# Attention scores in fp32 on four row groups of TensorE, in place of stacks of bf16 parts

**Trace summary.** How to read it: one execution, slowest core, us unless ns; L and a number is a source line. 1 busy time by engine, 2 the same in 40 slices (tenths; PEclk the granted TensorE clock), 3 DMA queues, 4 the chain that set the end, 5 groups by cost and what they waited for, 6 DMA issues and landing times.

```text
span 4120.6 us, 53725 instructions
## 1 busy us (share of the span) xinstructions
PE 3320.5 (81%) x16472; PEld 1735.2 (42%) x16472; DVE 2531.7 (61%) x5579; ACT 1717.0 (42%) x2723; POOL 685.7 (17%) x767
## 2 busy tenths in 40 slices
PE   7888888888899997788787887886787778678677
PEld 4343343433555555334343343363255236325423
DVE  6646666467222223666646666458947966985795
ACT  3434534455111121453435534435634643663462
POOL 2100111011000001011100111014412421441341
PEclk8898888988899998899899898988997999899899
DMA  2000000000200001000000000110000000000000
GB/s 85 6 1 1 6 1 6 1 1 1 99 0 5 5 8 68 1 6 1 6 1 1 6 1 1 54 42 1 1 12 1 1 1 12 1 1 12 1 1 6
DMA packets 13055, 47.66 MB, mean 12 GB/s; under 512 B 1376, under 2 KB 7776, under 8 KB 11104
## 3 DMA queue, kind: packets, MB, share of 16 engines
q1 hardware_dynamic: 12768, 44.10, 2.9%
HBM read 42.00 MB, written 2.10 MB: 11 GB/s over the span
## 4 chain that ended last, share of the span: by engine, by line
PE 54%; DVE 27%; issue 9%; ACT 5%; POOL 1%; DVEq 1%; DMA 1%; ACTq 0%; SPq 0%; POOLq 0%; another core or an unknown queue 0%
DVE nmax L1193 5%; PE A L950 5%; PE T L915 4%; DVE tmp L1230 4%; DVE tmp L1263 4%; PE T L738 3%; DVE top L1258 3%; PE S L764 3%; PE A L678 3%; PE A L908 3%; ACT stk L501 3%; PE O L774 3%; PE A L901 3%; PE A L774 3%; PE A L738 2%
## 5 line engine op out<-in xcount | busy, mean ns | idle before, releaser
L530 ACT ACTIVATE pT<-S 128x512 f32<-128x512 f32 x1024 | 549.8, 601 | 454.2 <-PE S L764 451.6
L501 ACT ACTIVATE stk<-T 96x1024 bf16<-96x1024 bf16 x288 | 276.1, 1034 | 385.2 <-PE T L696 385.2
L1193 DVE TENSOR_REDUCE nmax<-T 128x1 f32<-128x512 f32 x512 | 351.1, 686 | 135.0 <-PE T L738 125.2
L864 PE MATMUL T<-ident,pn 128*128 128x128 f32 x1344 | 232.9, 300 | 199.1 <-ACT pT L346 179.5
L764 PE MATMUL S<-stk 98*128 98x512 bf16 x1024 | 373.4, 390 | 21.0 <-ACT pT L530 20.9
L448 POOL TENSOR_TENSOR pn<-probs 128x512 f32<-128x512 f32 x256 | 324.6, 1268 | 393.0 <-ACT probs L557 393.0
L1193 DVE TENSOR_REDUCE nmax<-A 128x1 f32<-128x512 f32 x512 | 348.5, 681 | 3.9 <-PE A L738 1.5
L416 POOL TENSOR_SCALAR rstd<-mv 128x4 f32<-128x4 f32 x48 | 11.0, 230 | 1976.6 <-DVE mv L1082 1976.6
L696 PE MATMUL T<-identh,qk_tok 128*96 128x128 bf16 x2304 | 180.3, 233 | 130.7 <-ACT stk L501 85.1
L557 ACT ACTIVATE probs<-tmp,nmax 128x512 f32<-128x512 f32 x256 | 184.7, 722 | 231.5 <-DVE tmp L1230 231.5
L864 PEld LDWEIGHTS T<-ident,pn 128*128 128x128 f32 x1344 | 152.5, 148 | 297.0 <-ACT pT L346 265.3
(11 more groups left out here) (200 smaller groups left out, 6110.9 us busy)
## 6 DMA issues: line engine op xcount, KB each, us to landing
W<-in_w SPq DMA_DIRECT2D x4, 2048.0 KB, 12.9
cx<-in_ctxT SPq DMA_DIRECT2D x12, 512.0 KB, 4.2
W<-in_w SPq DMA_DIRECT2D x1, 4358.0 KB, 14.7
W<-in_w SPq DMA_DIRECT2D x1, 3328.0 KB, 16.6
stk<-in_pw SPq DMA_DIRECT2D x2, 1536.0 KB, 6.4
W<-in_w SPq DMA_DIRECT2D x1, 3072.0 KB, 13.6
stk<-in_pw SPq DMA_DIRECT2D x1, 2304.0 KB, 8.8
x_all<-in_x SPq DMA_DIRECT2D x4, 512.0 KB, 14.4
```

The costliest lines, as they stand in the source:

```text
L501: act.activation(qkst[0:STACK, h:h + 8, t * P:(t + 1) * P], STB[j][0:STACK, :].rearrange("p (h n) -> p h n", h=8), ACT.Copy).then_inc(stac ...
L530: act.activation(hT[:, i % 8, :], S[i % NS][:, :], ACT.Exp).then_inc(exp_ready.handle, 1)
L864: x = pe.transpose(T[j % 2][:, k * P:(k + 1) * P], pn[:, j % 3, k * P:(k + 1) * P], ident[:, :])
L1193: dve.tensor_reduce(nmax[:, m:m + 1], first[i % 2][:, :], AX.X, ALU.max, negate=True).then_inc(max_ready.handle, 1)
```

**Starting point.**

| | before |
|---|---|
| time, median of 3 runs | 4120.77 us |
| profiled execution: time, span | 4122.38 us, 4120.6 us |
| TensorE matmul busy | 3320.5 us (81%) |
| VectorE busy | 2531.7 us (61%) |
| ScalarE busy | 1717.0 us (42%) |
| GpSimd busy | 685.7 us (17%) |
| mean granted TensorE clock | 0.907 |
| chain of waits, share of the span | TensorE 54%, VectorE 27%, issue 9%, ScalarE 5% |

**Task.**

```python
def _attn(q, k, v):
    scale = 1.0 / math.sqrt(HEAD_DIM)
    scores = jnp.einsum('bqhd,bkhd->bhqk', q, k) * scale
    w = jax.nn.softmax(scores, axis=-1)
    out = jnp.einsum('bhqk,bkhd->bqhd', w, v)
...
q = _rope(q.reshape(B, L, N_HEADS, HEAD_DIM))
k = _rope(k.reshape(B, L, N_HEADS, HEAD_DIM))
...
sa = _attn(q, k, v) @ sa_out_w.T
```

**Change tried.** q and k are now projected with channels on the partitions and 512 tokens in a row, in fp32. A projection result holds 128 channels, eight heads; ScalarE writes it out twice, each time with a 0/1 mask by partition, so that each group of 32 rows holds one live head of 16 channels beside 16 rows of zeros. Each score is a single fp32 matmul over 32 rows, and the four heads of a step lie on four row groups. The 16 spare rows carry the maximum: after a transposition, VectorE adds the negative maxima into the spare rows of q, against rows of ones in k. For rope, TensorE multiplies by a permutation and VectorE and GpSimd do the rest. Only the first half of q and k is staged ahead of a soft attention; v and the second half are computed within its first five steps. The first scores have three PSUM banks in place of two. In the loop, the second score of a step's tile r and the first score that follows it are both on row group r. The factor 1/4 moves into the exponential. The final store is issued by GpSimd.

```diff
 # TensorE
-                            for k in range(KC):
-                                x = mm(A[t % 2][:, o:o + C], src[:, k, tok], w(L, name + sfx, k), start=k == 0, stop=k == KC - 1)
...
-                            for h in range(8):
-                                x = pe.transpose(bank[0:STACK, h * P:(h + 1) * P], qk_tok[:, u % 2, 8 * EIGHT[j] + h, :], identh[:, :])
+            def project(L, b, n, src_kv, m):
+                for s, (name, src) in enumerate((("q", xnT), ("k", src_kv))):
+                    gi = 2 * m + s
...
+                    for k in range(KC):
+                        x = mm(RAW[gi][:, :], w(L, name + ("2" if n else ""), k, m * P, (m + 1) * P), src[:, k, :], start=k == 0, stop=k == KC - 1)
+                    x.then_inc(raw_psum.handle, 1)
+            def turn(L, b, n, m):
...
+                    mm(TURNED[gi][:, :], swap[:, :], left[:, gi, :], start=True, stop=True).then_inc(turned_psum.handle, 1)
             def qkv(L, b, n, src_kv):
...
+                project(L, b, n, src_kv, 0)
+                if L == 0:
+                    turn(L, b, n, 0)
+            def qkv_rest(L, b, n, src_kv, c):
+                if c < 2:
+                    values(L, b, n, src_kv, c)
+                elif c == 2:
+                    project(L, b, n, src_kv, 1)
+                elif c == 3:
+                    if L == 0:
+                        turn(L, b, n, 1)
+                elif c == AHEAD - 1:
+                    stage_read(L, b, n)
...
-                    mm(first[i % 2][:, :], qkst[0:STACK, h, t * P:(t + 1) * P], qkst[0:STACK, H + h, :],
+                    g, t, r = c // NT, c % NT, j
...
+                    mm(F[i % 3][:, :], qT[rows(r), g, t * P:(t + 1) * P], kT[rows(r), g, :],
                        start=True, stop=True).then_inc(first_psum.handle, 1)
...
-                    for c in range(2 * NT):
-                        x = pe.transpose(Th[0][STACK:STACK + AUG, c * P:(c + 1) * P], mparts[:, h * NT + c, :], identh[:, :])
+                    for t in range(NT):
+                        x = pe.transpose(T[0][:, t * P:(t + 1) * P], negmax[:, g % 2, t, :], ident[:, :])
...
-                    mm(S[i % NS][:, :], qkst[0:STACK + AUG, H + h, k * P:(k + 1) * P], qkst[0:STACK + AUG, h, :],
+                    mm(S[i % NS][:, :], kT[rows(r), g, k * P:(k + 1) * P], qT[rows(r), g, :],
                        start=True, stop=True).then_inc(second_psum.handle, 1)
...
                             second_scores(s, r)
                         if c < steps:
                             first_scores(c, r)
-                        if c and c <= steps and c % NT == 0 and r in ROWS:
-                            if c == NT and r == ROWS[0]:
-                                all_stacks(L, b, n)
-                            max_rows(c // NT - 1, ROWS.index(r))
+                        if r == 1 and c and c <= steps and c % NT == 0:
+                            max_rows(c // NT - 1)
+                    if s < 0:
+                        qkv_rest(L, b, n, src_kv, c)
 # ScalarE
-            def stacks(L, b, n):
...
-                        act.activation(qkst[0:STACK, h:h + 8, t * P:(t + 1) * P],
-                                       STB[j][0:STACK, :].rearrange("p (h n) -> p h n", h=8), ACT.Copy).then_inc(stackT_ready.handle, 1)
+                def masked(m, p):
+                    for s, dst, ready in ((0, qT, q_ready), (1, kT, k_ready)):
...
+                        act.activation(dst[:, 2 * m + p, :], src, ACT.Identity, bias=biasM[:, bias_at(n, s, m, p)],
+                                       scale=masks[:, p:p + 1]).then_inc(ready.handle, 1)
 # VectorE
-            def qkv(L, b, n):
...
+            def rope_rows(L, b, n, m):
+                for gi in (2 * m, 2 * m + 1):
+                    dve.wait_ge(turned_psum.handle, turned_psum.at(L, b, 4 * n + gi + 1))
+                    dve.tensor_tensor(hT[:, 4 + gi, :], TURNED[gi][:, :], ropeT[:, 1, :], ALU.mult).then_inc(turned_read.handle, 1)
...
-                    dve.tensor_copy(qkst[STACK:STACK + AUG, h:h + 2, :],
-                                    Th[0][STACK:STACK + AUG, :].rearrange("p (h n) -> p h n", h=2)).then_inc(mrow_ready.handle, 1)
+                    dve.tensor_tensor(qT[:, g, :], qT[:, g, :], T[0][:, :], ALU.add).then_inc(mrow_ready.handle, 1)
```

More of the change, by code:

```diff
@@ L43 @@
 ROLL = 64
-STACK = 6 * D
 QSC = D ** -0.5
@@ L50 @@
 G = 4
-TLAG = 2
 AHEAD = 5
-EIGHT = [0, 2, 1, 3]
-ROWS = [1, 3]
-AUG = 2
+ROW = 32
 U = KC * C
@@ L233, in four_layers @@
         xT_act = prog("xT_act", lns, [1] * 4)
[L234 to L242, removed]
+        raw_psum = prog("raw_psum", [8, 0, 8, 8])
+        raw_read = prog("raw_read", [8, 0, 0, 0])
+        turned_psum = prog("turned_psum", [8, 0, 0, 0])
+        turned_read = prog("turned_read", [8, 0, 0, 0])
+        cos_ready = prog("cos_ready", [8, 0, 0, 0])
+        roped = prog("roped", [8, 0, 0, 0])
+        q_ready = prog("q_ready", [8, 0, 8, 8])
+        k_ready = prog("k_ready", [8, 0, 8, 8])
+        v_psum = prog("v_psum", [4, NT, 4, 4])
+        v_out = prog("v_out", [4, 0, 4, 4])
+        v_ready = prog("v_ready", [0, NT, 4, 4])
+        rope_wide, ropeT_psum, ropeT_ready = sem("rope_wide"), sem("ropeT_psum"), sem("ropeT_ready")
+        masks_ready = sem("masks_ready")
+        biasT_psum = prog("biasT_psum", [0] * 4, [0, 0, 1, 1])
+        biasM_ready = prog("biasM_ready", [0] * 4, [0, 0, 1, 1])
         scores_ready = prog("scores_ready", other)
@@ L246, in four_layers @@
         max_ready = prog("max_ready", tiles)
[L247 to L250, removed]
+        mrow_psum = prog("mrow_psum", [H // G * n if s_ else 0 for n, s_ in zip(atts, soft)])
+        mrow_ready = prog("mrow_ready", [H // G * n if s_ else 0 for n, s_ in zip(atts, soft)])
         exp_ready = prog("exp_ready", tiles)
@@ L321, in group_end, with head, rows, bias_at @@
             return G * per * (g + 1) + per
+        def head(i):
+            g, r = i // G, i % G
+            return 8 * (g // 2) + 2 * r + g % 2
+        def rows(r):
+            return slice(ROW * r, ROW * r + ROW)
+        def bias_at(n, s, m, p):
+            i = 8 * n + 4 * s + 2 * m + p
+            return slice(i, i + 1)
         def scale_shift(L, mi, half):
@@ L418, in ln, with qkv @@
                 pool.tensor_tensor(rstd[:, 1, :], rstd[:, 0, :], mhalf[:, :], ALU.pow).then_inc(rstd_ready.handle, 1)
-            def stacks(L, b, n):
[L422 to L435, removed]
+            def qkv(L, b, n):
+                if L == 0:
+                    for gi in range(4):
+                        i = 4 * n + gi
+                        pool.wait_ge(raw_read.handle, raw_read.at(L, b, i + 1))
+                        pool.tensor_tensor(hT[:, gi, :], left[:, gi, :], ropeT[:, 0, :], ALU.mult).then_inc(cos_ready.handle, 1)
+                    return
+                bo = BCOLS[L]["qkv2" if n else "qkv"] + 2 * C
+                for pair in range(2):
+                    v = vz[:, 2 * pair:2 * pair + 2, :, 0:D]
+                    pool.wait_ge(v_out.handle, v_out.at(L, b, 2 * n + pair + 1))
+                    pool.tensor_tensor(v, v, BB[:, bo:bo + C].rearrange("p (o h d) -> p o h d", o=1, d=D).to_broadcast([P, 2, H, D]),
+                                       ALU.add).then_inc(v_ready.handle, 1)
             def attention(L, b, att):
@@ L452, in attention @@
                         pool.tensor_scalar(pn[:, i % 3, :], probs[:, i % 2, :], rsum[:, i:i + 1], 1.0, ALU.mult, ALU.mult).then_inc(pn_ready.handle, 1)
+            pool.wait_ge(first_in, 16 * 3)
+            pool.sem_inc(passed, 1)
+            for i in range(2):
+                pool.tensor_copy(left[:, i, :].rearrange("p (t h d) -> p t h d", d=D, h=8),
+                                 rope[:, i, :, 1, :].rearrange("p t (o d) -> p t o d", o=1).to_broadcast([P, NT, 8, D])).then_inc(rope_wide, 1)
             for L in range(LAYERS):
                 ln(L, None, 1)
+                if L == 0:
+                    pool.wait_ge(ropeT_ready, 2)
+                if L >= 2:
+                    pool.wait_ge(loaded.handle, loaded.before(L, 3))
+                    pool.sem_inc(passed, 1)
                 step.reset()
[L457 to L461, removed]
                 with pool.Fori(0, B) as b:
@@ L468, in _ @@
                         if L != 1:
-                            stacks(L, b, a)
+                            qkv(L, b, a)
                         attention(L, b, att)
@@ L481, in _ @@
             act.activation(condS[:, :, :], condT[:, :, :], ACT.Silu).then_inc(cond_ready, 1)
+            act.wait_ge(masks_ready, 1)
+            act.wait_ge(ropeT_psum, 1)
+            for i in range(2):
+                act.activation(ropeT[:, i, :], T[i][:, :], ACT.Copy).then_inc(ropeT_ready, 1)
             def ln(L, b, n, dst, mi, roll=0):
@@ L493, in ln, with qkv, raw, values @@
                 x.then_inc(xT_act.handle, 1)
[L495 to L500, removed]
```

(177 more changed lines are left out.)

207 lines of the change are left out of this document (67 added, 140 removed).

**Effect.** Run time went up by 7.7%.

The change made the kernel slower: 4445.01 us median (4434.46 to 4447.4, four runs) against 4123.52 us for the kernel before (four runs, the three given above and one more), a ratio of 1.0773 (95% interval 1.075 to 1.0797).

What follows compares the result with a forecast made beforehand. It took staging's chain over four engines, then a loop alternating score matmuls and products with TensorE busy 53 of 59 us, as bounds. Near 370 us saved in staging less 320 us back in loops gave about 4060 us, range 3700 to 4270.

Steps and rivals of the forecast that it cites:

- the lead: First-score steps ahead of each soft attention's loop: the rest of staging moves there and should mostly fit, 15 us long.
- layer 3's attention: Layer 3's eight attentions: only a staging saving of 9 us each was forecast, nothing for their scores.
- the loop: Eleven mixed steps in each of 16 soft attentions: about 1.8 us longer each, 320 us back.
- staging: Ahead of attentions: about 20 us saved in each of 16 soft ones, 9 us in layer 3's eight, near 370 us.
- Row groups: Scores on TensorE: row groups expected to run side by side, as four fp32 products on column groups did in 1.06 us.
- the forecast's band of 4.5 to 5.4 us: Loop steps with both score kinds: four pairs take 3.5 to 4.4 us, a step 4.5 to 5.4 instead of 3.3.
- each pair pass the next as its second member starts: Loop scores: second and first score on one group run in turn, the next pair passing only at the second's start.
- a TensorE that does not run row groups side by side: Rival in the loop: eight scores take 7 us, a step 8 us, time near 4600 us; no separate chance given.
- all four groups kept busy: Rival in the loop: step stays 3.3 us, 370 us or more kept, time near 3720 us; no separate chance given.

**Why the prediction was wrong.**

The prediction was a small gain, 4060 us in a range of 3700 to 4270 us; measured were 4445 us, a loss of 321 us. Against the forecast's sum, the lead took 197 us that the sum put at nothing, layer 3's attention took 117 us that it left out, the loop took 84 us more than its 320 us, and staging gave back 29 us more than its 370 us.

**The main cause.** An fp32 score holds its row group of TensorE for 0.85 to 0.96 us, where a bf16 score over 96 rows started 0.22 us after the one before; and the kernel's order puts four rounds of such scores, and the products, in one chain per step. With q and k in bf16 in the very same layout and order the kernel took 3874.26 us (one execution), 571 us less: the shortest step with both kinds of score at full clock (2.4 GHz) fell from 4.81 to 2.70 us. The shared row group alone has 233 us in it: with the first scores of a step on other groups than their second scores, in fp32, the kernel took 4212.02 us; about 150 us of that are the shorter steps, and most of the rest goes with a better clock in the loops, 0.98 in place of 0.93. The fp32 scores thus cost more than the 399 us that the cheaper staging gave back, and with the groups apart the kernel is still slower by 2.2%.

**What held.** Staging was expected to give back 320 us in the soft attentions and 72 us in layer 3, 392 us where the forecast's own sum said near 370; it gave 313 and 86 us. Row groups were expected to run side by side, and they do: three second scores start together, and four scores within 0.02 us when their groups differ. The Trainium skill, page "TensorE: Matmul & The Clock Gate", section "Why this matters for your kernels", says that small matmuls on distinct row groups run concurrently and that one over 32 rows takes as long as one over 128; the trace agrees, with 0.96 us for three of them at once, and 3.70 us for four projection matmuls over 128 rows, 0.93 us each.

**The step that failed: the lead.** The lead is the first five steps of an attention, with first scores and no second ones. That the rest of staging "should mostly fit" into it had no number behind it, and the sum took zero for it. The leads grew from 235 to 432 us, 197 us. There was little room to fit into: in the kernel before, TensorE was itself busy in 199 of those 235 us, at a mean clock of 0.60, and in the changed kernel the moved work keeps it busy for 174 us of the leads. Nor does most of the moved work run while VectorE is busy. It stands behind a step's fourth first score, which waits for the first maximum; VectorE then finishes and waits. In the changed kernel's timeline:

```profile
355.61 1.28 DVE L1274 TENSOR_REDUCE negmax<-A 128x1 f32<-128x512 f32 x2
355.75 1.12 PE L840 MATMUL T<-stk 32*128 32x512 f32 x2 [0.77 <-DVE negmax L1274]
356.80 3.70 PE L750 MATMUL S<-xnT,W 128*128 128x512 f32 x8
356.91 0.69 DVE L1274 TENSOR_REDUCE negmax<-T 128x1 f32<-128x512 f32 x1
...
361.59 1.29 DVE L1274 TENSOR_REDUCE negmax<-A 128x1 f32<-128x512 f32 x2 [3.99 <-PE T L840]
```

The projections of the second half take 3.70 us, and VectorE is idle for 3.99 us until the next first scores are there. Taking this work out of the lead again brought the leads down by 141 us, at a price of 89 us in staging; the kernel then took 4385.32 us. The fp32 first scores have a share too: with the moved work in place and bf16 scores the leads were 111 us shorter than with fp32 scores. The two shares overlap, so they do not add up to 197 us. Whether the same work would fit if it were issued while VectorE is busy was not run.

**Mis-sized: the loop.** It was put at 320 us (eleven steps with both kinds of score in each of 16 attentions, 1.8 us each) and measured at 404 us. One loop of the kernel before and two of the changed kernel, of the same code in two batch rows (length, busy us of each engine, clock):

```profile
340.60:398.50 57.90, 51.90 (x310) 15.74 (x308) 36.96 (x67) 37.09 (x69) 0.00 (x0) 1.00 0.01 1
...
2406.70:2485.00 78.30, 73.19 (x382) 25.21 (x381) 34.96 (x58) 37.97 (x69) 0.00 (x0) 1.00 0.00 1
...
1814.20:1907.30 93.10, 87.98 (x384) 30.29 (x381) 35.15 (x58) 38.10 (x69) 0.00 (x0) 0.82 0.00 1
```

At full clock a loop grew by 20.4 us, the difference of the first two lines, or some 326 us in 16; there the forecast's 320 us is nearly right, but by luck. The eleven steps grew by 14.4 us in an attention, about 230 us in all: the forecast took 3.3 us for each of them, and before they took 3.31 to 4.12 us, with the change 4.81 to 5.43 us. That lies in the forecast's band of 4.5 to 5.4 us, though by another schedule: the forecast had each pair pass the next as its second member starts, and the trace shows whole rounds. Left out were the last five steps of an attention, which hold second scores alone and take 3.85 to 4.44 us instead of 2.39 to 3.33 us; with the loop's close they add 6.0 us in an attention, about 96 us in all. The remaining 78 us or so go with loops that begin at a low granted clock, as that of the third line does.

**Left out: layer 3's attention.** Only its staging was in the sum. Its windowed scores lie four to a bank on one row group and took 1.15 us a tile instead of 0.40 us; they cost 71 us, and the other attention 45 us. With bf16 scores the two took 164.0 and 744.2 us, close to the 161.3 and 742.1 us before.

**The rivals.** The forecast had 4600 us for a TensorE that does not run row groups side by side; that did not happen. It had 3720 us for all four groups kept busy and the step at 3.3 us; that did not happen either: with the groups apart the step is 3.99 us, since the fourth scores still wait for a bank and run as a round of their own.

**What to carry to other kernels.**

When a matmul's type or length changes, count how many of them stand in one chain per step, with the bank waits between them, and not only how much of the engine they fill. Matmuls on different row groups overlap, so neighbours that depend on nothing should lie on different groups; two on one group are two links. Work moved into another engine's shadow counts as free only if its own engine has idle time there and the order of issue lets it run in that shadow: read how busy the engine already is in that stretch, and look for what the queue's head waits for just ahead of it.

**What the runs showed of the hardware.**

A matmul can start ahead of one that comes earlier in the program, where the earlier one's row group is taken: in a step of the changed kernel the second and third second scores start with the first at 415.45 us, and the first scores that stand between them in the program start at 416.41 us. With bf16 scores in the same order the distance is 0.23 us. The Trainium skill, page "TensorE: Matmul & The Clock Gate", section "The mechanism", says that matmuls start and end in program order, without reordering; the trace differs here by 0.96 us, and the measurement decides.

The granted clock is not a property of the code alone: within one execution of the changed kernel the same loop took 78.3 us at a mean clock of 1.00 in one batch row and 93.1 us at 0.82 in another. Weighted by length, the 16 loops ran at 0.99 in the kernel before, 0.93 with the change, 0.98 with the groups apart and 0.72 with bf16 scores. The runs do not show what decides it.
